# An adaptive-norm transformer layer on eight cores: score banks from three to two, rough scores in four banks, x and the gates off TensorE

**Profiler page.** The page is one execution under the profiler, slowest core; times in us unless marked ns, Lnnn a source line. Parts: engine busy times, 40 slices in busy tenths (PEclk is TensorE's granted clock), DMA queues, the critical chain, the costliest instruction groups (busy, mean ns, idle before and its releaser), DMA issues.

```text
span 134.7 us, 4023 instructions; the slowest of 8 cores (134.0 to 134.7 us)
## 1 busy us (share of the span) xinstructions
PE 126.9 (94%) x1506; PEld 84.2 (63%) x1507; DVE 111.3 (83%) x258; ACT 80.7 (60%) x223; POOL 90.3 (67%) x110
## 2 busy tenths in 40 slices
PE   6998986979999999999999999999999999999991
PEld 2353342437367466665765756658879996999990
DVE  0767978999899999999999999978654696999861
ACT  4226367395759559578786476783846712777450
POOL 1236115669599979999999999999999954020000
PEclk9999999999999999999999999999999999999999
DMA  3995679980785792495288399298020000000011
GB/s 96 220 171 167 157 154 231 215 150 34 156 173 107 172 242 98 101 210 125 60 181 161 85 198 170 49 204 186 18 78 5 0 5 0 0 5 2 5 39 39
DMA packets 11523, 15.06 MB, mean 112 GB/s; under 512 B 1456, under 2 KB 7632, under 8 KB 11504
## 3 DMA queue, kind: packets, MB, share of 16 engines
q1 hardware_dynamic: 11216, 14.57, 49.2%
q10 hardware_dynamic: 288, 0.23, 0.6%
HBM read 8.06 MB, written 0.43 MB: 63 GB/s over the span
## 4 chain that ended last, share of the span: by engine, by line
PE 55%; POOL 25%; DVE 9%; issue 6%; ACT 3%; DVEq 0%; ACTq 0%
POOL probs_lo L562 19%; PE twin L1256 5%; PE twin L1385 4%; PE twin L1507 4%; PE twin L1396 3%; PE twin L1365 3%; DVE row_max L1008 3%; PE twin L1421 3%; PE twin L1423 2%; PE twin L1422 2%; PE twin L1548 2%; PE twin L1553 2%; PE twin L1569 2%; PE twin L1568 2%; PE twin L1567 2%
## 5 line engine op out<-in xcount | busy, mean ns | idle before, releaser
L562 POOL TENSOR_TENSOR probs_lo<-probs 128x512 f16<-128x512 f32 x56 | 56.7, 1044 | 4.5 <-DVE probs L1018 4.3
L1008 DVE TENSOR_REDUCE row_max<-twin 128x2 f32<-128x1024 f32 x28 | 34.2, 1221 | 0.3 <-PE twin L1365 0.2
L705 ACT ACTIVATE probs<-twin 128x294 f32<-128x294 f32 (+1 forms) x56 | 20.1, 360 | 10.2 <-PE twin L1396 9.8
L1018 DVE TENSOR_TENSOR probs<-twin,exp_bias 128x218 f32<-128x218 f32 (+1 forms) x56 | 23.6, 440 | 2.6 <-ACT twin L707 2.3
L707 ACT ACTIVATE twin<-twin 128x218 f32<-128x218 f32 (+1 forms) x56 | 22.9, 409 | 0.0
L1421 PEld LDWEIGHTS twin<-v_hi,probs 128*128 128x128 bf16 x224 | 20.4, 97 | 2.5 <-POOL probs_lo L562 1.4
L1421 PE MATMUL twin<-v_hi,probs 128*128 128x65 f16 x224 | 21.8, 194 | 0.2 <-POOL probs_lo L562 0.2
L1422 PE MATMUL twin<-v_lo,probs 128*128 128x64 f16 x224 | 21.7, 193 | 0.0
L1423 PE MATMUL twin<-v_hi,probs_lo 128*128 128x65 f16 x224 | 21.7, 193 | 0.0
L1385 PE MATMUL twin<-op_a 128*128 128x512 f16 x56 | 21.4, 383 | 0.2 <-DMA op_b<-parts 0.2
L1396 PE MATMUL twin<-op_b 73*128 73x512 f16 x56 | 21.3, 380 | 0.0
(11 more groups left out here) (165 smaller groups left out, 309.3 us busy)
## 6 DMA issues: line engine op xcount, KB each, us to landing
op_a<-parts SPq DMA_DIRECT2D x32, 128.0 KB, 2.5
w_raw<-in_w SPq DMA_DIRECT2D x13, 256.0 KB, 4.3
exp_bias<-bias_scratch SPq DMA_DIRECT2D x8, 384.0 KB, 5.4
op_b<-parts SPq DMA_DIRECT2D x16, 128.0 KB, 2.4
x<-in_x SPq DMA_DIRECT2D x1, 256.0 KB, 3.5
w_raw<-in_w SPq DMA_DIRECT2D x2, 128.0 KB, 6.0
wmod<-in_wmod SPq DMA_DIRECT2D x1, 256.0 KB, 7.7
out_y<-x SPq DMA_DIRECT2D x2, 128.0 KB, 2.1
```

What stands on the lines that cost most here:

```text
L562: pool.tensor_tensor(probs_lo[:, o:o + S], probs[:, o:o + S], probs[:, o:o + S].bitcast(BF16)[:, 1:2 * S:2], ALU.subtract).then_inc(lo_poo ...
L705: act.activation(probs[:, o + q0:o + q1], st_bank(n, hh, kt)[:, q0:q1], ACT.Exp)
L1008: dve.reduce_max(row_max[:, t:t + TPB + 1:TPB], ROUGH[:, :].rearrange("p (h c) -> p h c", c=S), AXX).then_inc(top_done, 2)
L1018: dve.tensor_tensor(probs[:, o + q0:o + q1], st_bank(n, hh, kt)[:, q0:q1], exp_bias[:, g2 - c0:g2 - c0 - (q1 - q0):-1], ALU.mult).then_inc ...
```

**Old kernel.**

- time, median of 3 (lowest to highest): 136.48 us (136.46 to 136.59)
- the profiled execution: time, span: 136.59 us, 134.7 us
- spans of the eight cores: 134.0 to 134.7 us
- granted TensorE clock: 1.0 of full speed on every core
- busy share TensorE, VectorE, ScalarE, GpSimd: 94, 83, 60, 67%
- chain that ended last: PE, POOL, DVE, issue, ACT: 55, 25, 9, 6, 3%

**Task.**

```python
h = layernorm(x) * (1 + ca) + sa                    # ca, sa, ga, ...: six rows of silu(c) @ wmod
q, k, v = h @ Wq, h @ Wk, h @ Wv                    # 16 heads of 64
weights = softmax(q @ k.T + position_bias)          # no scale; relative bias by bucket
x = x + ga * ((weights @ v) @ Wo)                   # ga, gb kept away from zero: |g| >= 0.25
h = layernorm(x) * (1 + cb) + sb
top1 = argmax(h @ gate_w.T)                         # 2 experts
x = x + gb * (sum_e relu((h masked by e) @ w1[e] + b1[e]) @ w2[e] + b2[e]
              + relu(h @ sw1 + sb1) @ sw2 + sb2)    # and the shared FFN
```

**Change tried.** Exact scores use two banks (0 and 1) instead of three, so a score waits for the band product of the score two before. Rough scores alternate between two pairs of banks (2 and 3, 4 and 5). The maxima are turned in bank 5, and the contexts of all but the last pair in the attention's own bank 6, so attention of the next pair waits for the copy of the turned contexts. x is no longer put into the residual banks by matmuls: VectorE adds it (`add_rows`) before the statistics, GpSimd adds the bias row into `y` (`keep_rows`). The gate rows go through DRAM and are broadcast by DMA instead of a matmul with ones. The far rows of the first two heads are copied straight from SBUF. The orders on all engines are changed; the main ones are shown.

```diff
         def st_bank(n, hh, kt):
-            return bank[(8 * n + 4 * hh + kt) % 3]
-        TURN, PV, PROJ = bank[3], bank[6], bank[7]
-        ROUGH = twin[2]
+            return bank[kt % 2]
+        TOPS, PV, PROJ = bank[5], bank[6], bank[7]
+        def rough_twin(t):
+            return twin[1 + t % 2]
+        LAST_TURN = bank[3]
...
             def rough_scores(n, t):
-                pe.wait_ge(top_done, 8 * n + 2 * t)
+                pe.wait_ge(top_done, 8 * n + 2 * t - 2)
+                if t == 1:
+                    pe.wait_ge(mrow_done, n)
             def scores(n, hh, kt):
-                if idx >= 3:
-                    pe.wait_ge(band_done, idx - 2)
+                if idx >= 2:
+                    pe.wait_ge(band_done, idx - 1)
             def attend(n, hh):
-                if 2 * n + hh > 0:
-                    pe.wait_ge(norm_done, 2 * n + hh)
+                if hh == 1:
+                    pe.wait_ge(norm_done, 2 * n + 1)
+                elif n > 0:
+                    pe.wait_ge(ctx_out, n)
             def scores_unit(u):
-                pe.wait_ge(band_done, 8 * LAST + u - 2)
+                pe.wait_ge(band_done, 8 * LAST + u - 1)
-            def keep_x(half):
...
-                pe.matmul(RESID_BANKS[half][:, HALVES[half]], ident, x[:, HALVES[half]], start=True, stop=False)
-            def spread_the_gates():
...
-                pe.matmul(TURN[:, 0:3 * P], ones[:, :], gate_diag[:, :], start=True, stop=True).then_inc(spread_gate, 1)
             def turn_context(n):
                 pe.wait_ge(norm_done, 2 * n + 2)
-                pe.wait_ge(mrow_done, min(n + 3, PAIRS))
                 for t in range(TPB):
-                    mm = pe.transpose(TURN[:, t * P:t * P + P], ctx_n[:, t * P:t * P + P], ident)
+                    mm = pe.transpose(PV[:, t * P:t * P + P], ctx_n[:, t * P:t * P + P], ident)
```

TensorE's order in a pair, `for it in range(1, LAST - 1)`:

```diff
-                project(it + 2, 0)
+                rough_scores(it + 1, 2)
                 scores(it, 0, 0)
                 scores(it, 0, 1)
-                rough_scores(it + 1, 2)
+                project(it + 2, 0)
+                attend(it - 1, 1)
                 scores(it, 0, 2)
+                scores(it, 0, 3)
+                rough_scores(it + 1, 3)
                 project(it + 2, 1)
-                attend(it - 1, 1)
-                rough_scores(it + 1, 3)
-                scores(it, 0, 3)
                 scores(it, 1, 0)
                 scores(it, 1, 1)
-                project(it + 2, 2)
+                turn_context(it - 1)
                 turn_tops(it + 1)
                 rough_scores(it + 2, 0)
+                project(it + 2, 2)
                 scores(it, 1, 2)
                 scores(it, 1, 3)
                 attend(it, 0)
                 rough_scores(it + 2, 1)
-                turn_context(it - 1)
```

GpSimd's end of the attention, VectorE's sum and GpSimd's new steps, and the gates' way through DRAM:

```diff
                 if it in (4, 6):
                     ffn_weights_lo(it - 2)
-            gate_weights_lo()
             lo(LAST - 1, 0, 0)
-            ffn_weights_lo(max(3, 0))
+            b2_row()
...
-            ffn_weights_lo(4)
+            ffn_weights_lo(max(3, 0))
             ffn_gated(5)
             lo_unit(0)
...
             lo_unit(6)
+            ffn_weights_lo(4)
+            keep_rows(0)
             inverse_std(1, 0)
+            gate_weights_lo()
             ffn_weights_lo(5)
+            keep_rows(1)
             inverse_std(1, 1)
...
+            def keep_rows(half):
+                pool.wait_ge(x_sum, half + 1)
+                pool.wait_ge(b2_ready, 1)
+                pool.tensor_tensor(y[...], x[...], gate_row(2, 2), ALU.add).then_inc(x_kept, 1)
...
+            def add_rows(half):
+                dve.wait_ge(resid, half + 1)
+                dve.tensor_tensor(x[:, HALVES[half]], x[:, HALVES[half]], RESID_BANKS[half][:, HALVES[half]],
+                                  ALU.add).then_inc(x_sum, 1)
...
+            sp.dma_start(gate_scratch.rearrange("k p -> p k"), gates[:, 0:3]).then_inc(gates_out, 16)
...
+                    sp.dma_start(gate_rows[:, :], gate_scratch.rearrange("k p -> (k p)").unsqueeze(0).to_broadcast([P, 3 * P])
+                                 ).then_inc(rows_in, 16)
```

VectorE's start of the attention:

```diff
-            first_tops(0)
-            first_tops(1)
-            pair_lo_part(1, 0)
+            first_top(0, 0)
...
+            first_top(1, 3)
             dve.wait_ge(mod_mm, 2)
             dve.tensor_copy(mod[:, 2:6], bank[1][:, 2:6]).then_inc(mod_out, 1)
+            pair_lo_part(1, 0)
+            tops(1, 0)
             gates_from_mod()
-            tops(1, 0)
             band(0, 0, 0)
+            pair_lo_part(2, 0)
             band(0, 0, 1)
             tops(1, 1)
-            pair_lo_part(2, 0)
             pair_lo_part(2, 1)
             band(0, 0, 2)
-            tops(1, 2)
             v_lo_part(0)
             band(0, 0, 3)
+            tops(1, 2)
+            band(0, 1, 0)
             tops(1, 3)
-            band(0, 1, 0)
```

More of the change, by code:

```diff
@@ L215, in adaln_program @@
         mod = sb("mod", [P, 6])
-        gate_diag = sb("gate_diag", [P, 3 * P])
         gate_rows = sb("gate_rows", [P, 3 * P])
-        gates = sb("gates", [P, 6])
-        b2_sum = sb("b2_sum", [P, 2])
-        b2g = sb("b2g", [P, 1])
+        gates = sb("gates", [P, 8])
+        y = sb("y", [P, S])
         gate_step = sb("gate_step", [P, 1])
@@ L534, in lo_part @@
                 pool.wait_ge(proj_copied, POOL_PARTS.index((n, k)) + 1)
+                pool.wait_ge(qkv_hi, nth(n, k))
                 copy = COPIES[n, k]
@@ L578, in ffn_gated @@
                 pool.wait_ge(ffn_in[k], 16)
-                pool.wait_ge(rows_done, 1)
+                pool.wait_ge(rows_in, 16)
                 pool.tensor_tensor(block, block, gate_row(1, PAIR_COLS // P), ALU.mult).then_inc(w2_gated, 1)
@@ L596, in out_weights_gated, with b2_row @@
                     pool.wait_ge(*pair_loaded(i, WO))
-                pool.wait_ge(rows_done, 1)
+                pool.wait_ge(rows_in, 16)
                 weights = w_raw[:, n * PAIR_COLS:(n + 2) * PAIR_COLS].rearrange("p (n c) -> p n c", n=2)[:, :, WO:WO + P]
                 pool.tensor_tensor(weights, weights, gate_row(0, 2), ALU.mult).then_inc(wo_gated, 1)
+            def b2_row():
+                pool.wait_ge(rows_in, 16)
+                pool.tensor_tensor(gate_rows[:, 2 * P:3 * P], gate_rows[:, 2 * P:3 * P], gate_rows[:, P:2 * P],
+                                   ALU.mult).then_inc(b2_ready, 1)
+            def keep_rows(half):
+                pool.wait_ge(x_sum, half + 1)
+                pool.wait_ge(b2_ready, 1)
+                pool.tensor_tensor(y[:, HALVES[half]].rearrange("p (t c) -> p t c", c=P),
+                                   x[:, HALVES[half]].rearrange("p (t c) -> p t c", c=P),
+                                   gate_row(2, 2), ALU.add).then_inc(x_kept, 1)
             def gate_difference():
@@ L607, in gate_weights_lo @@
                 pool.tensor_tensor(gate_lo[:, :], gate32[:, :], gate_hi[:, :], ALU.subtract).then_inc(gate_split, 1)
+            pair_weights_lo(0, WV)
+            pair_weights_lo(1)
+            lo_part(1, 1)
+            pair_weights_lo(2)
             lo(0, 0, 0)
@@ L760, in exponential_unit @@
                 act.activation(st[:, first:end], st[:, first:end], ACT.Exp).then_inc(exp_done, 1)
[L762 to L770, removed]
             def gate_weights():
@@ L833, in _ @@
                 max_rows_out(it + 1)
-                if it == 5:
-                    gate_weights()
+                context_out(it - 1)
+                if it in (3, 5):
+                    ffn_weights_hi((it - 3) // 2)
                 v_hi_part(it + 2)
@@ L866, in _ @@
             relu(1)
+            ffn_weights_hi(2)
             relu(2)
@@ L933, in gates_from_mod @@
             def gates_from_mod():
-                raw, size, sign = mod[:, 2:6:3], gates[:, 2:4], gates[:, 4:6]
+                raw, above, below = mod[:, 2:6:3], gates[:, 3:5], gates[:, 5:7]
                 dve.wait_ge(mod_out, 1)
-                dve.tensor_scalar(size, raw, -1.0, None, ALU.mult)
-                dve.tensor_scalar(sign, raw, 0.0, 2.0, ALU.is_ge, ALU.mult)
+                dve.tensor_scalar(above, raw, 0.25, None, ALU.max)
+                dve.tensor_scalar(below, raw, -0.25, None, ALU.min)
                 dve.tensor_scalar(mod[:, 4:5], mod[:, 4:5], 1.0, None, ALU.add)
-                dve.tensor_tensor(b2_sum[:, 0:1], b2T[:, 0:1], b2T[:, 1:2], ALU.add)
+                dve.tensor_tensor(gates[:, 7:8], b2T[:, 0:1], b2T[:, 1:2], ALU.add)
                 dve.drain()
-                dve.tensor_tensor(size, size, raw, ALU.max)
-                dve.tensor_scalar(sign, sign, -1.0, None, ALU.add)
-                dve.tensor_tensor(b2_sum[:, 1:2], b2_sum[:, 0:1], b2T[:, 2:3], ALU.add)
+                dve.scalar_tensor_tensor(above, raw, 0.0, above, ALU.is_ge, ALU.mult)
+                dve.scalar_tensor_tensor(below, raw, 0.0, below, ALU.is_lt, ALU.mult)
```

(180 more changed lines are left out.)

199 lines of the change are left out of this document (96 added, 103 removed).

**Outcome.** Slower: a run takes 16.5% more time than it did.

| | before | changed |
|---|---|---|
| time, median (lowest to highest) | 136.47 us (136.45 to 136.59) | 158.67 us (158.31 to 159.64) |
| ratio to before, 95% interval | | 1.1645 (1.1584 to 1.1706) |
| spans of the cores (profiled execution) | 134.0 to 134.7 us | 152.1 to 156.5 us |
| mean granted clock by core (profiled execution) | 1.0 | 0.934 to 0.952 |

The changed kernel is 22.2 us slower. The first lines of its page: engines' busy tenths in 40 slices of 3.9 us, the granted clock and the DMA share.

A forecast was written before the change was run, and what follows sets the result against it. Chain bound by TensorE to about 61 us, GpSimd to about 99, then TensorE. Savings of 1.94 and 0.5 us, less 0.6 for score banks, tail about even: some 1.9 less, 134.6 us (133.0 to 136.4).

The forecast's parts named there:

- the gates' matmul: Gate spreading on TensorE, while TensorE sets the pace: removing this matmul takes 0.84 us off the chain.
- GpSimd's side of the sum: GpSimd, attention: gate split (0.39) and an FFN weight split (1.11) leave the chain, bias product 0.4 added, 0.7 gone; 1.1 us saved.
- where GpSimd leads: Pairs paced by GpSimd: two score banks lose nothing; while TensorE leads, 0.2 us per pair, 0.6 in three.
- The strongest way to the other side: Score banks: round not covered, TensorE waits 4.2 us in all, GpSimd runs dry, 138.3 us; slower given 0.16.
- the rival's figure: Two score banks: TensorE waits 0.6 us in each of seven pairs, 4.2 in all.
- The start: Before pair 1's first maximum: gates' VectorE steps no longer ahead, second bank pair for rough scores; perhaps 0.5 us saved.
- The tail: Kernel's end: second product of x with the identity goes, 0.43 us; VectorE adds x instead, about the same 0.4.

**Why the prediction was wrong.**

The forecast was 134.6 us, 1.9 us faster; the change made the kernel 22.2 us slower, 158.67 us.

**Main cause: the three gate vectors written to DRAM.** The change takes them off TensorE by writing 128 x 3 values from 128 partitions into three rows of DRAM, 384 separate runs of 4 bytes, and broadcasting them back. The write took 16.4 to 20.0 us on the eight cores of the changed kernel. SyncE waits for it ahead of the row maxima of pair 1, TensorE stands still from 34 to 52 us, and its clock drops to half until 58 us. With only this part undone the kernel took 139.86 us (18.8 less); with only this part put into the kernel before, 155.5 us (18.9 more).

**The step that failed: the gates' matmul counted as a saving of 0.84 us, and nothing for what replaces it.** The sum had a term for the matmul removed and none for the write, the wait and the broadcast put in, and gave no reason for that. The write's size (1.5 KB) and the time at which GpSimd first uses the rows (46 us) don't show the cost; three other things do. The time of such a write goes roughly by its runs: the same bytes in 128 runs of 12 bytes landed in 6.2 to 8.1 us, and the kernel took 147.41 us. The write stands in SyncE's order ahead of transfers that TensorE needs at 34 us. And what is issued behind it is held up whether anyone waits or not: with the wait moved one pair later the maxima of pair 1 still took 20.06 us to land and the kernel took 165.6 us. The term should have been a loss of 18.8 us in place of a gain of 0.84.

The Trainium skill, DMA: Bandwidth & Descriptors, Specifications, asks for 512 bytes or more in a transfer for full rate and says that below this the engine does a read-modify-write. This case agrees that runs far below 512 bytes are dear, at 43 to 52 ns for each of 4 bytes and 48 to 63 ns for each of 12; that a read-modify-write is what costs it, no run here shows.

**GpSimd's side of the sum, 1.1 us saved: the work left, but not the time.** The sum passed over the other moves in GpSimd's order. The steps on FFN weights were put three or four splits earlier in their pairs, ahead of the landing of their loads: with the gates by matmul GpSimd waited 1.58 and 1.50 us for loads. With these steps and ScalarE's casts back at their later places, the time fell from 139.86 to 137.45 us. Even then GpSimd came to the last pair's units at 102.06 us against 102.34 before on the slowest cores (101.6 against 102.3 in the median of the eight), 0.3 to 0.7 us earlier and not 1.1. On the slowest core it was busy 57.91 of the 60 us from 40 to 100 us, against 59.09 before, so the saved work came back as idle time, part of it waits for band products. The forecast had put nothing for those where GpSimd leads. Whether the second score bank lost is behind them wasn't tried alone.

**The strongest way to the other side: not the one that came.** It named the two score banks and 138.3 us. Banks and orders together, with the gates by matmul and the FFN steps late, gave 137.45 us, 0.6% above before (ratio 1.0037 to 1.0079). The sum without its 0.84 for the gates' matmul would have this kernel about 1.0 us faster than before; it was 0.8 us slower (137.45 against 136.62 us). So what the prediction did look at has the sign wrong too. TensorE's weight loads waited 6.1 us for band products ahead of scores, against 2.0 before. That is about 0.6 us more for each of seven pairs, the rival's figure, but the matmuls themselves waited for band products only 0.9 us, and TensorE was busy 59.08 of the 60 us from 40 to 100 us, against 59.97 before.

**The start, 0.5 us saved: gained and gone again.** With the gates by matmul and the FFN steps late SyncE issued the maxima of pair 1 at 31.14 us against 31.89 before, but GpSimd came to its first product with the gate rows at 46.55 us against 46.39 (slowest cores).

**The tail: about even in the sum, some 1.4 us lost.** Adding x on VectorE costs what its matmul cost, as forecast (0.43 us on the chain, against 0.43 for the matmul). But from GpSimd's first split of the last pair to the end the eight cores took 33.6 to 33.8 us in place of 32.1 to 32.4, and the inverse deviation of the second half began 16.5 us after that split in place of 15.5. The sum had no term for GpSimd's new product into `y`, which stands ahead of each inverse deviation. Here are the second of these products and the inverse deviation behind it:

```profile
117.84 0.72 POOL L617 TENSOR_TENSOR y<-x,gate_rows 128x256 f32<-128x256 f32 x1
118.53 0.70 POOL L515 TENSOR_TENSOR rstd<-var_eps,minus_half 128x2 f32<-128x2 f32 x1
```

In the first half VectorE's step ahead of the inverse deviation took 0.58 us in place of 0.17 and the inverse deviation itself 1.09 in place of 0.72. Which of these costs the 1.4 us isn't isolated. GpSimd's 4.4 us wait for ScalarE's last weight cast isn't it: with the cast early and the wait gone, the inverse deviation of the second half still began 16.7 us after that split on a core at full clock.

The half clock had its share in the main loss: from 52 to 58 us TensorE worked at 1.2 GHz. By my estimate that cost about 3 us, as 6 us of work at half clock are 3 us at the full one. The Trainium skill, TensorE: Matmul & The Clock Gate, What's actually happening, gives two states, 1.2 and 2.4 GHz, set by how busy the engine has been. The trace agrees: the granted clock of 40 to 50 us, where TensorE did nothing, is 0.50.

**What to carry to other kernels.**

Count the separate runs of a DMA, not only its bytes, and what stands behind it in the same queue. A write that scatters a few hundred single values to DRAM took 16 to 20 us here, some twenty times the 0.84 us of the matmul it replaced, and the transfers issued in the next 5 us were held up with it. A vector that lies across partitions and is wanted along a row is cheaper spread by TensorE (0.84 us here). When a diff moves steps of a full engine to an earlier place, check for each what it waits for: a weight load that landed in time before may not now.

**What the runs showed of the hardware.**

All of this was seen with eight cores doing the same at once; one core alone wasn't tried.

- A DMA of 384 runs of 4 bytes from 128 partitions to DRAM landed after 16.4 to 20.0 us, and the same data as 128 runs of 12 bytes after 6.2 to 8.1 us. A write of 128 KB in long rows (`far_scratch`) landed after 3.1 us in the changed kernel.
- What is issued behind such a write is held up too: weight loads of 256 KB landed after 20.9 us in place of 5.3. With SyncE's wait for the write moved one pair later, SyncE stood 12.9 us in the issue of two ordinary copies.
- On each core of the changed kernel VectorE waited 8.5 to 12.2 us for something that the profile only calls remote, with the attention it reads long finished, and went on within 0.4 us of the landing of the write. What it waited for stays open. The Trainium skill, Runtime: NRT & Kernel Launch, Instruction fetch mechanics, has each engine fetch its instructions by DMA in blocks of 16 KiB, and one instruction packet of 0.02 MB did take 3.2% of 16 engines' time from 24 to 46 us on the slowest core, by my estimate 0.032 x 16 x 22 = 11 us. But the two don't go together over the cores: by the same estimate the packet took 4 us on core 2, with a wait of 12.2 us, and 17 us on core 7, with one of 11.2.
- With ScalarE's last weight cast early, TensorE's clock was at half for about 3 us in the tail on four to seven of eight cores, behind a gap in which TensorE was busy 2.25 of 4 us on one of them. The kernel took 139.47 us in place of 137.45 with the cast late. But in the same execution two cores with the same 2.25 us kept their clock, and one with 2.58 lost it, so what decides it stays open.
